# Odd cores: the input projections and the prefix state in one block, every third prefix step by GpSimd, and the border between the two cores of a pair at token 1280 instead of 1408

### Which function is being tuned?

```python
x_in, z = jnp.split(x @ W_in, 2, axis=-1)                  # 256 -> 512 + 512
x_conv = silu(causal_conv_4_taps(x_in) + conv_b)           # u, 512 channels
A = -jnp.exp(A_log)                                        # 16 states
Bm, Cm = jnp.split(x_conv @ W_x, 2, axis=-1)
dt = softplus(x_conv @ W_dt + b_dt)
def step(h, ins):
    u_t, dt_t, B_t, C_t = ins
    dA = jnp.exp(dt_t[:, :, None] * A)
    h = dA * h + (dt_t * u_t)[:, :, None] * B_t[:, None, :]
    return (h, jnp.einsum('bdn,bn->bd', h, C_t))
y = lax.scan(step, h0, xs) + x_conv * D
return (y * silu(z)) @ W_out
```

### What was edited?

On odd cores `late_inputs` takes the place of `projection` and `prefix_state`. It convolves straight from PSUM (before, ScalarE copied the projected input to SBUF first), prepares tokens 0 to 1023 in full, and then begins the prefix steps on them (two tiles to a step, 64 steps), among which the projections, the convolution of three units and the dt of tokens 1024 to 2047 are placed; 16 steps on tokens 1024 to 1279 follow. The sums of dt are taken apart for the two stretches, and the front state is scaled by one factor. GpSimd takes every third step. With SPLIT at 1280 the odd core scans 384 + 384 tokens, the even core 1280 tokens.

```diff
-SPLIT = 1408
+SPLIT = 1280
...
-SECOND = Part(SEQ, SPLIT, [(SPLIT, 384), (SPLIT + 384, 256)], False)
+SECOND = Part(SEQ, SPLIT, [(SPLIT, 384), (SPLIT + 384, 384)], False)
...
+            if part.start:
+                with ExitStack() as g:
+                    late_inputs(part, g, tile, sem, bank, ident, ones, xT, w_dt, w_x, cw, cb, bdt, a_neg, bc_dram, u, dt, dtu, b_cols,
+                                da, h, halo, bc, kept, state, weights)
+            else:
...
-            if part.start:
-                with ExitStack() as g:
-                    prefix_state(nc, part, g, tile, sem, bank, ident, ones, tok, u, dt, dtu, b_cols, a_neg, da, h, state)
...
-def prefix_state(nc, part, s, tile, sem, bank, ident, ones, tok, u, dt, dtu, b_cols, a_neg, da, h, state):
+def late_inputs(part, s, tile, sem, bank, ident, ones, xT, w_dt, w_x, cw, cb, bdt, a_neg, bc_dram, u, dt, dtu, b_cols, da, h,
+                halo, bc, kept, state, weights):
...
+    FRONT, REST = SPAN, before - SPAN
...
+    late_dt = [(m, j) for j in range(2) for m in range(KI)]
+    groups = [range(g, min(g + 2, tiles)) for g in range(0, tiles, 2)]
     steps = [(g, n) for g in range(len(groups)) for n in range(STATE)]
-    by_pool = [k for k in range(len(steps)) if k % 4 == 1]
-    by_dve = [k for k in range(len(steps)) if k % 4 != 1]
...
+    S, FRONT_STEPS = len(steps), FRONT // (2 * P) * STATE
+    by_pool = [k for k in range(S) if k % 3 == 1]
+    by_dve = [k for k in range(S) if k % 3 != 1]
+    exps = [bank(4, 2), bank(2, 2)]
+    products = [dtu[:, r, 0:SPAN] for r in range(3)]
+    in_place = [spare, dtu[:, 3, 0:SPAN]]
+    IN_PROJ = {5: 0, 6: 8, 7: 16}
+    DT, EVERY = 36, 4
...
+            pool.memset(flat_h[:, 0:tiles * STATE * STATE + 32], 0.0).then_inc(cleared, 1)
+            pool.wait_ge(weights.w_dt_in, 16)
+            pool.tensor_copy(w_halves[0][:, :, :], w_dt[:, :, :]).then_inc(wh, 1)
+            pool.wait_ge(wh, 1)
+            pool.tensor_tensor(w_halves[1][:, :, :], w_dt[:, :, :], w_halves[0][:, :, :].bitcast(F32), ALU.subtract)\
+                .then_inc(wl, 1)
+            for v in range(KI):
+                low(pool, v, ul)
+            pool.wait_ge(wk, 3)
+            pool.wait_ge(wk_dve, 1)
             for x, k in enumerate(by_pool):
                 pool.wait_ge(ex_p, x + 1)
                 pool.tensor_tensor(product(k), product(k), u[:, :, cols(steps[k][0])], ALU.mult).then_inc(wr_p, 1)
+                if k == 4:
+                    low(pool, 4, ul)
+                elif k == 28:
+                    low(pool, 5, ul)
+                elif k == 31:
+                    low(pool, 6, ul)
...
+            in_proj(2)
+            in_proj(3)
+            pe.wait_ge(cv, 1)
+            in_proj(4)
+            pe.wait_ge(weights.w_dt_in, 16)
+            pe.wait_ge(uu, KI)
+            dt_proj(0)
+            pe.wait_ge(wl, 1)
+            pe.wait_ge(ul, KI)
+            dt_proj(1)
+            pe.wait_ge(du, 1)
+            dt_proj(2)
+            turn_dtu(0)
+            pe.wait_ge(cv, 5)
+            turn_sums(0)
+            pe.wait_ge(du, 2)
+            dt_proj(3)
+            for m in (1, 2):
+                pe.wait_ge(wk, m)
+                turn_dtu(m)
+                pe.wait_ge(rk, m)
+                turn_sums(m)
+            pe.wait_ge(wk, 3)
+            for k in range(KI):
+                last = bc_slice(0, k)
+            last.then_inc(bcr, 1)
+            turn_b(0)
+            pe.wait_ge(rk, 3)
+            turn_sums(3)
+            turn_dtu(3)
+            pe.wait_ge(du, KI)
+            pe.wait_ge(cleared, 1)
+            pe.wait_ge(wk_dve, 1)
+            clear(0)
             pe.wait_ge(bw, 1)
...
             for k, (g, n) in enumerate(steps):
                 if k in by_pool:
                     pe.wait_ge(wr_p, by_pool.index(k) + 1)
                 else:
                     pe.wait_ge(wr_d, by_dve.index(k) + 1)
                 for j, i in enumerate(groups[g]):
-                    last = pe.matmul(bank(0)[32 * j:32 * j + STATE, :], b_wide[:, i, n, :],
+                    row = 32 * (2 * (k % 2) + j)
+                    last = pe.matmul(bank(0 if k < FRONT_STEPS else 1)[row:row + STATE, :], b_wide[:, i, n, :],
                                      product(k)[:, :, j * P:(j + 1) * P], start=False, stop=True,
-                                     tile_position=(0, 32 * j), skip_group_check=True)
+                                     tile_position=(0, row), skip_group_check=True)
                 last.then_inc(mm, 1)
...
+                for v, first in IN_PROJ.items():
+                    if first <= k < first + 2 * KC:
+                        if k == first:
+                            if v == 5:
+                                pe.wait_ge(bk, 1)
+                            else:
+                                pe.wait_ge(cv, v)
+                        last = in_proj_slice(v, k - first)
+                        if k == first + 2 * KC - 1:
+                            last.then_inc(pr, 1)
+                if 27 <= k < 27 + KI:
+                    if k == 27:
+                        pe.wait_ge(uu, 2 * KI)
+                    last = bc_slice(1, k - 27)
+                    if k == 26 + KI:
+                        last.then_inc(bcr, 1)
+                if k == 33:
+                    turn_b(1)
+                y, q = (k - DT) // EVERY, (k - DT) % EVERY
+                if 0 <= y < 2 * KI and q < 3:
+                    if y == 0 and q == 0:
+                        pe.wait_ge(ul, KI + 3)
+                        pe.wait_ge(ul_dve, 1)
+                        pe.wait_ge(cv, 2 * KI)
+                    if y >= 2 and q == 0:
+                        pe.wait_ge(du, KI + y - 1)
+                    last = late_dt_slice(y, q)
+                    if q == 2:
+                        last.then_inc(dr, 1)
+                m, q = (k - DT - 9) // EVERY, (k - DT - 9) % EVERY
+                if 0 <= m < KI and q == 0:
+                    pe.wait_ge(dd, KI + m + 1)
+                    if m == 0:
+                        pe.wait_ge(bk, 2)
+                    else:
+                        pe.wait_ge(rk, KI + m)
+                    turn_late(m, dtu[:, m, FRONT:before], wt)
+                if 0 <= m < KI and q == 2:
+                    pe.wait_ge(wk_dve, m + 2)
+                    turn_late(m, rest_after[:, m, 1:REST + 1], rt)
+                if k == FRONT_STEPS - 1:
+                    pe.wait_ge(rk, 2 * KI)
+                    clear(1)
+                    pe.wait_ge(bw, 2)
+                if k == FRONT_STEPS + 4:
+                    pe.wait_ge(sk, 1)
+                    by_state(0)
+            pe.wait_ge(sk, 2)
+            by_state(2)
 
...
...
+            silu(4)
+            act.preload_act_table_set("natural_log_exp_and_others")
+            act.activation(a_neg[:, :], a_neg[:, :], ACT.Exp).then_inc(weights.a_exp, 1)
+            exp_ln(0, dtu[:, 0, 0:FRONT])
+            exp_ln(1, dtu[:, 1, 0:FRONT])
+            exp_ln(2, dtu[:, 2, 0:FRONT])
+            keep_dtu(0)
+            keep_sums(0)
+            exp_ln(3, dtu[:, 3, 0:FRONT])
+            keep_dtu(1)
+            keep_sums(1)
+            keep_dtu(2)
+            keep_sums(2)
+            copy_bc(0)
+            keep_b(0)
+            keep_sums(3)
+            act.wait_ge(rk, KI)
+            act.wait_ge(weights.a_neg_ready, 1)
+            act.wait_ge(wk_dve, 1)
+            for k in range(S):
+                if k == FRONT_STEPS:
+                    act.wait_ge(rk, 2 * KI)
                 decay(k)
+                if k == 2:
+                    high(4)
+                elif k == 6:
+                    first_tap(5)
+                elif k == 14:
+                    first_tap(6)
+                elif k == 22:
+                    first_tap(7)
+                elif k == 26:
+                    silu(5)
+                    silu(6)
+                    silu(7)
+                    act.preload_act_table_set("natural_log_exp_and_others")
+                elif k == 27:
+                    high(5)
+                elif k == 28:
+                    high(6)
+                elif k == 29:
+                    high(7)
+                elif k == 33:
+                    copy_bc(1)
+                elif k == 37:
+                    keep_b(1)
+                y, q = (k - DT - 6) // EVERY, (k - DT - 6) % EVERY
+                if 0 <= y < 2 * KI and q == 0:
+                    exp_ln(KI + y, dtu[:, late_dt[y][0], late_at(y)])
+                m, q = (k - DT - 14) // EVERY, (k - DT - 14) % EVERY
+                if 0 <= m < KI and q == 0:
+                    act.wait_ge(rt, KI + m + 1)
+                    act.activation(dt[:, m, FRONT:before], bank(1)[:, 0:REST], ACT.Copy).then_inc(rk, 1)
...
...
+            front = slice(0, FRONT)
+            for v in range(KI + 1):
+                conv(v)
+            dve.tensor_reduce(pick, ident[:, :].rearrange("p (j n) -> p n j", n=32)[:, 0:STATE, :], AX.X, ALU.add)
```

(232 more changed lines are left out.)

138 lines of the change are left out of this document (95 added, 43 removed).

### What did one profiled run look like?

How to read it: one execution, slowest core, us unless ns; L and a number is a source line. 1 busy time by engine, 2 the same in 40 slices (tenths; PEclk the granted TensorE clock), 3 DMA queues, 4 the chain that set the end, 5 groups by cost and what they waited for, 6 DMA issues and landing times. The chain is left out here.

```text
span 793.9 us, 10317 instructions; the slowest of 8 cores (769.7 to 793.9 us)
## 1 busy us (share of the span) xinstructions
PE 666.4 (84%) x3688; PEld 479.5 (60%) x3688; DVE 551.3 (69%) x1035; ACT 417.2 (53%) x652; POOL 277.2 (35%) x165
## 2 busy tenths in 40 slices
PE   3979878999999699999998598866666688998885
PEld 1656667888888578889983145455111116876764
DVE  0796776776777557755565946767786776999954
ACT  2754342232222245432325548655888878998940
POOL 3420463021100010025513510310555544999950
PEclk9999987999999879999999799987898997999998
DMA  5524303000000000000002000000000003111220
GB/s 108 176 57 158 159 1 85 0 1 1 1 0 1 0 1 1 2 1 1 2 7 80 0 7 0 8 0 1 0 1 0 1 1 75 52 60 42 54 73 33
DMA packets 20515, 24.91 MB, mean 31 GB/s; under 512 B 5332, under 2 KB 15702, under 8 KB 20198
## 3 DMA queue, kind: packets, MB, share of 16 engines
q1 hardware_dynamic: 20454, 24.15, 10.6%
HBM read 22.53 MB, written 1.61 MB: 30 GB/s over the span
## 5 line engine op out<-in xcount | busy, mean ns | idle before, releaser
L2225 DVE TENSOR_TENSOR_SCAN h<-da,state,PS 128x384 f32<-128x384 f32 (+1 forms) x128 | 99.0, 859 | 6.5 <-PE PS L2080 5.2
L997 DVE SCALAR_TENSOR_TENSOR acc<-PS,rw,acc 128x192 f32<-128x192 f32 x192 | 70.7, 413 | 34.6 <-PE PS L914 16.6
L1930 DVE TENSOR_TENSOR tok<-PS,u 128x1536 f32<-128x1536 f32 (+1 forms) x48 | 75.8, 1620 | 23.5 <-PE PS L1963 16.0
L1990 ACT ACTIVATE PS<-dt,a_neg 128x1536 f32<-128x1536 f32 (+1 forms) x48 | 68.1, 1428 | 10.5 <-DVE tok L1930 10.0
L1903 POOL TENSOR_TENSOR da<-da,u 128x1536 f32<-128x1536 f32 (+1 forms) x16 | 50.9, 3183 | 64.5 <-ACT da L1985 64.5
L2208 POOL TENSOR_TENSOR hc<-h,c_sb 128x768 f32<-128x768 f32 (+1 forms) x43 | 66.5, 1565 | 14.6 <-DVE h L2225 13.9
L2080 PE MATMUL PS<-ident,tok 128*128 128x128 f32 x320 | 59.4, 292 | 11.5 <-DVE h L2225 7.1
L825 POOL TENSOR_TENSOR mix<-attn,rw 128x1024 f32<-128x1024 f32 x16 | 30.4, 1904 | 108.0 <-PE PS L1242 78.9
L914 PE MATMUL PS<-wmoh_hi,xhi 128*128 128x512 f32 x192 | 63.0, 410 | 3.1 <-POOL xlo L874 3.1
L1963 PE MATMUL PS<-tok,h 128*16 128x512 f32 x264 | 52.7, 653 | 15.2 <-DVE tok L1930 15.1
L914 PE MATMUL PS<-wmoh_lo,xhi 128*128 128x512 f32 x192 | 61.7, 403 | 0.0
(11 more groups left out here) (284 smaller groups left out, 1578.8 us busy)
## 6 DMA issues: line engine op xcount, KB each, us to landing
toep<-kernel_rows SPq DMA_DIRECT2D x1, 4096.0 KB, 20.2
scratch<-in_Wmoh SPq DMA_DIRECT2D x2, 1536.0 KB, 8.7
c_sb<-bc_rows SPq DMA_DIRECT2D x16, 192.0 KB, 3.1
xT<-in_xT SPq DMA_DIRECT2D x4, 512.0 KB, 8.9
tok<-in_x SPq DMA_DIRECT2D x1, 2048.0 KB, 13.8
c_sb<-bc_rows SPq DMA_DIRECT2D x16, 128.0 KB, 2.9
wo_in<-in_Wo SPq DMA_DIRECT2D x1, 1024.0 KB, 5.7
w_x_in<-in_W_in SPq DMA_DIRECT2D x2, 512.0 KB, 5.8
```

What stands on the lines that cost most here:

```text
L997: op = dve.scalar_tensor_tensor(acc[:, i % 2, e % 4, :], expert(e), rw[:, i, e:e + 1], acc[:, i % 2, e % 4, :], ALU.mult, ALU.add)
L1930: dve.tensor_tensor(product(k), shaped(exps, x, k), u[:, :, cols(steps[k][0])], ALU.mult).then_inc(wr_d, 1)
L1990: act.activation(shaped(exps, x, k), dt[:, :, cols(g)], ACT.Exp, scale=a_neg[:, n:n + 1])\
L2225: dve.tensor_tensor_scan(h[:, s_ % 2, m, 0:width], da[:, s_ % 2, m, 0:width], fill_bank(("b", s_, m))[:, 0:width], first, ALU.mult, ALU.ad ...
```

### How fast was the old version?

| | |
|---|---|
| median of 3 runs | 794.49 us |
| the profiled execution's own time | 795.68 us |
| its span on the slowest core (core 3) | 793.9 us |
| odd cores 1, 3, 5, 7 | 791.6, 793.9, 791.6, 788.2 us |
| even cores 0, 2, 4, 6 | 771.8, 769.7, 770.9, 775.2 us |
| core 3, end of the projections (last dtu by VectorE) | 532.3 us |
| core 3, prefix state, to the last write of the state | 532.6 to 656.4 us |
| core 3, scan, first to last instruction on VectorE | 662.8 to 763.1 us |
| core 3 from 544 to 650 us (prefix steps), busy | PE 75.1, DVE 78.4, ACT 90.5, POOL 49.5 of 106 us; granted clock 0.87 |
| core 3 from 653 to 768 us (scan), busy | PE 100.5, DVE 100.8, ACT 100.2, POOL 97.6 of 115 us; granted clock 0.96 |

### Did it help?

Run time went up by 2.1%.

The changed kernel takes 811.34 us (median of 4 runs, 811.25 to 812.11), the kernel before 794.5 us beside it: a ratio of 1.0211, 95% interval 1.0192 to 1.023. The forecast was 784 us. In some executions of every one of these kernels the cores of one die are granted a lower clock and the time is some per cent longer; the times given here are those of the other executions.

The account below looks back on a forecast made before the run. The prediction took the odd cores' path from projections to end as the bound: the state 32 us earlier, less 22 us for longer scan and output, makes 10 us faster, 784 us (range 768 to 799).

Parts of the forecast that it names:

- What bounds the kernel: Odd cores set the end, at 788 to 794 us against 770 to 775 us for the even ones.
- The longer scan and output stage, +22 us: Odd cores' end: 16 scan steps of 384 instead of 256 tokens add 18 us, one more output tile about 4 us.
- The way to the first step, 487 us: Odd cores before the prefix steps: convolutions 20 us, dt and sums about 35, turning and copying 5; steps begin near 487 us.
- 80 prefix steps with 45 us of other TensorE work among them, "with some waits 130 to 135 us": Odd cores' prefix: TensorE limits, about 1 us per step plus near 45 us of projections and turns; 130 to 135 us.
- the 624 us at which I had the state ready: End of the odd cores' prefix steps: state ready near 624 us instead of 656 us, 32 us earlier.
- The 73.7 us behind the rate of 1 us a step: TensorE in the prefix: 73.7 us for 64 larger steps, cited for about 1 us per step at 1024 columns.
- 198 us (426 to 624): Odd cores, from where the convolutions begin at 426 us to the state, forecast ready near 624 us.
- 32 us off for what is shorter up to the state: Odd cores' stretch from the convolutions to the state: forecast to end 32 us earlier, against 22 us of added scan and output.
- The strongest way to the other side: In-order queues of four engines, waiting at inserted pieces, stretch the 80 steps to 150 us or more; about 802 us; slower 0.14.

### Why was the prediction wrong?

Forecast was 784 us (768 to 799), faster, with a chance of 0.14 for slower. The kernel takes 811.34 us against 794.5. The main cause is the border: it gave the odd cores, which end last, 128 tokens more to scan and to put out. With the border moved to 1280 alone, in the old structure, the kernel takes 810.07 us (ratio 1.0199). The joint block, which was to pay for that and more, gave nothing.

- **What bounds the kernel: right.** The odd cores end last before and after (788 to 794 us, then 804 to 809), and the 40 us that the even ones save buy nothing.
- **The longer scan and output stage, +22 us: right in size.** The scan grew from 100.3 to 116.8 us and what follows it from 30.8 to 35.0 us, 20.7 together. With the border back at 1408 in the new structure the ratio is 1.0052. The border shortens the prefix too, by 4.7 us on the odd cores, counted from the end of layer 0, but tokens are dearer in the scan than in the prefix.
- **The way to the first step, 487 us: right.** It began at 490.2 us. The convolutions that read PSUM kept their pace beside GpSimd: 15.7 us for twelve taps (four units), where one unit with its taps in SBUF took up to 11 us beside GpSimd's splitting of the weights before. That fits the Trainium skill, GPSIMD Engine Reference, section Specifications, which puts the contention on VectorE's instructions with two SBUF inputs; a tap from PSUM has one.
- **80 prefix steps with 45 us of other TensorE work among them, "with some waits 130 to 135 us": the step that failed.** They took 161 us. The sum was 80 us for the steps and 45 for the rest, so it left 5 to 10 us for waiting. TensorE's work came out near it, 128.9 us (part of it at the lower clock); it was idle for 32 us. The mis-sized term is this waiting. (487 and 130 to 135 us give 617 to 622; the 624 us at which I had the state ready holds 2 us or more that no term names. The 73.7 us behind the rate of 1 us a step are 52.7 us of steps multiplied by VectorE and 21.0 of steps multiplied by GpSimd.) The second part, from the first matmul of the late dt on, took 82.5 us with TensorE busy for 72.2. The first part, 36 steps with three units of projection, convolution and SiLU, took 78.5 us with TensorE busy for 56.7. There each unit is a chain TensorE, ScalarE, VectorE and back to TensorE, and each link stands in an in-order queue among the steps' own work, so each makes all three run dry in turn (waits of 3.3, 4.5, 5.1 and 2.1 us for one unit).
- **The lower clock came with it.** TensorE's granted clock over the first part was 0.83, against 0.96 after it. A step of four matmuls took 1.90 us where the granted clock was 0.50 (1.2 GHz) and 1.04 us where it was 1.00 (2.4 GHz). The slow one shown came after waits of 3.1 and 1.3 us with one step between them:

```profile
509.75 1.90 PE L2092 MATMUL PS<-dtu,h 128*16 128x512 f32 x4 [1.30 <-DVE dtu L2364]
...
513.42 1.04 PE L2092 MATMUL PS<-dtu,h 128*16 128x512 f32 x4
```

  The page TensorE: Matmul & The Clock Gate of the Trainium skill, section Why this matters for your kernels, advises against idle gaps between bursts of matmuls for this reason. The trace agrees as far as it goes: TensorE's longest waits in this part were 3.3 and 3.1 us, and with the units ahead of the steps, where the part was granted 0.93, 2.1 and 2.0 us.
- **What the run with the three units ahead of the steps shows.** Apart from their PSUM banks and two table loads the rest was as in the changed kernel. The first part took 47.8 us, all steps 130.8 us, and the kernel 792.1 and 795.0 us in two executions, level with the kernel before. Of the 30.7 us that the part lost, 21.7 are idle time of ScalarE that is gone and 9 are ScalarE's work that moved away (2.6 of them two table loads). The work ahead of the steps grew by 12.6 us, so the state gained 17.6 us. That is not the gain that I forecast: from the first tap on VectorE to the state I had put 198 us (426 to 624); it takes 225.2 us in the changed kernel and still 207.7 us with the units ahead. How much of the waiting came from the lower clock, and how much from the one pair of PSUM banks that the three units shared, was not separated.
- **The gain was also credited to the wrong change.** I took 32 us off for what is shorter up to the state, without asking what the border alone gives there. It gives 4.7 us of the way from layer 0 to the state (mean of the odd cores, 236.0 to 231.3 us), so the 5.2 us between the two traces are not the block's. The block as written gives nothing: at the same border it takes 1.2 us longer than the separate blocks, which the kernel's times can't resolve (1.0211 and 1.0199, with intervals that overlap), and at the old border the joint block makes the kernel 0.5% slower.
- **The strongest way to the other side was the one that came.** It was named, the in-order queues stretching the steps to 150 us or more, with about 802 us at its end. They stretched to 161, and the forecast's own sum with 161 us in place of 130 to 135 gives 811 to 813 us. The chance of 0.14 was too low for a kernel in which four engines hand over at every step.
- GpSimd at every third step was not the cause: at every fourth the kernel takes 810.36 us, and the odd cores write the state 1.6 us sooner.

### What carries over to other kernels?

When work is woven into a loop of several in-order engines, don't price it by the busiest engine's sum. Write down each inserted chain with its handovers and ask, for each link, what stands behind it in the same queue and how many steps the buffers let that engine run ahead. The dear kind here was a chain that comes back to its own engine with one buffer for all its rounds: it left TensorE busy for 56.7 of 78.7 us. The late dt, which went through two banks in turn, left it busy for 72.2 of 82.5 us. When a border between cores moves, price it by itself first: it must take work from the cores that end last, and here it gave them more (20.7 us of scan and output against 4.7 us of prefix). And when two traces are compared, look first whether their cores entered the part in question at the same time: with the border moved alone the slowest core wrote the state 9.2 us earlier than before, and 3.1 of these it had already when it came out of layer 0.

### What did the runs show of the hardware?

- VectorE's operations with two SBUF inputs stand still while GpSimd multiplies in SBUF, also very small ones. A tap of 2 columns took 2.15 us beside a GpSimd multiply of 2.34 us, and 0.22 us without; the product of 1024 columns with one input in PSUM keeps its 1.2 us. The SBUF — State Buffer page of the Trainium skill, section Terms, says of the shared port pair that the loser blocks for the other's whole instruction; the 2.15 us agree.

```profile
505.01 2.34 POOL L1962 TENSOR_TENSOR da<-da,u 128x1024 f32<-128x1024 f32 x1 [3.81 <-ACT da L2205]
...
508.13 2.35 POOL L1962 TENSOR_TENSOR dtu<-dtu,u 128x1024 f32<-128x1024 f32 x1 [0.78 <-ACT dtu L2205]
```

```profile
505.23 2.15 DVE L2293 SCALAR_TENSOR_TENSOR da<-halo,cw,da 128x2 f32<-128x2 f32 x1
507.29 1.27 DVE L2295 SCALAR_TENSOR_TENSOR da<-PS,cw,da 128x1022 f32<-128x1022 f32 x1
508.48 1.21 DVE L2364 TENSOR_TENSOR dtu<-PS,u 128x1024 f32<-128x1024 f32 x1
...
542.70 0.22 DVE L2293 SCALAR_TENSOR_TENSOR da<-halo,cw,da 128x2 f32<-128x2 f32 x1
```

- With a quarter less of such multiplies (20 instead of 27) the nine halo taps took 296 instead of 898 ns each, but the kernel's time did not move beyond its interval.
